# Picking the experts from the scaled weights, and loading and splitting the first weights in halves

### What is the reference?

```python
logits = jnp.mean(x, axis=1) @ Wr + br
routing_weights = jax.nn.softmax(logits, axis=-1)
capacity = float(math.ceil(N * CAPACITY_FACTOR / E))
expected_loads = routing_weights.sum(axis=0) * (N / B)
scale = jnp.where(expected_loads > capacity, capacity / expected_loads, 1.0)
routing_weights = jax.nn.softmax(routing_weights * scale, axis=-1)
...
top_w, top_i = jax.lax.top_k(rw_tok, K)          # K = 2
top_w = jax.nn.softmax(top_w, axis=-1)
h = jax.nn.gelu(jnp.einsum('nd,edf->enf', xf, W1) + b1[:, None, :], approximate=False)
y = jnp.einsum('enf,efd->end', h, W2) + b2[:, None, :]
...
out = _layer_norm(out + x, gamma, beta)
```

### Which lines change?

The scale becomes a minimum: the scaled weight is min(weight, CAP / N), one operation for eight. The picks are made from these scaled weights, ahead of the second softmax, which now follows the copy of the indices. Each expert's W1 is loaded by two transfers of 256 KB, each with a semaphore; the rounding waits for each half and the low part is subtracted by halves. The W1 products of a block run over the high part of both halves first (4 matmuls), then over the low part (2), and in the first group each waits for its own half.

```diff
-            for e, pick in enumerate(picks):
-                sp.dma_start(W1raw[:, e * DC:(e + 1) * DC, :], W1_d[bass.ds(pick, 1), :, :].rearrange("o (c p) f -> p (o c) f", p=P)).then_inc(s_w1[e], 16)
+                for c in range(DC):
+                    sp.dma_start(W1raw[:, e * DC + c, :], W1_d[bass.ds(pick, 1), c * P:(c + 1) * P, :].rearrange("o p f -> p (o f)")).then_inc(s_w1[e * DC + c], 16)
...
             for e in range(TOP):
-                act.wait_ge(s_w1[e], 16)
                 for c in range(DC):
+                    act.wait_ge(s_w1[e * DC + c], 16)
                     nc.scalar.copy(W1h[:, e, c, :], W1raw[:, e * DC + c, :]).then_inc(s_W1h, 1)
...
-            act.wait_ge(s_W1l, TOP)
+            act.wait_ge(s_W1l, TOP * DC)
...
             softmax(R(1), 0, NX, R(2))
 
-            me.link(nc.vector.tensor_scalar(R(3), R(2), float(N), None, ALU.mult))
-            me.link(nc.vector.reciprocal(R(4), R(3)))
-            me.link(nc.vector.tensor_scalar(R(4), R(4), CAP, None, ALU.mult))
-            me.link(nc.vector.tensor_scalar(R(5), R(3), CAP, None, ALU.is_gt))
-            me.link(nc.vector.tensor_scalar(R(6), R(3), CAP, None, ALU.is_le))
-            me.link(nc.vector.tensor_tensor(R(4), R(4), R(5), ALU.mult))
-            me.link(nc.vector.tensor_tensor(R(4), R(4), R(6), ALU.add))
-            me.link(nc.vector.tensor_tensor(R(7), R(2), R(4), ALU.mult))
-            softmax(R(7), 1, NX, R(8))
-
+            me.link(nc.vector.tensor_scalar(R(7), R(2), CAP / N, None, ALU.min))
+
+            left_of = R(7)
             for e in range(TOP):
-                me.link(nc.vector.tensor_reduce(rs[0:1, 4 + e:5 + e], R(8), AX, ALU.max))
-                me.link(nc.vector.tensor_scalar(R(9), R(8), S(4 + e), float(NX), ALU.is_lt, ALU.mult))
+                me.link(nc.vector.tensor_reduce(S(12 + e), left_of, AX, ALU.max))
+                me.link(nc.vector.tensor_scalar(R(9), left_of, S(12 + e), float(NX), ALU.is_lt, ALU.mult))
                 me.link(nc.vector.tensor_tensor(R(9), R(9), iota[0:1, 0:NX], ALU.add))
                 me.link(nc.vector.tensor_reduce(rs[0:1, 6 + e:7 + e], R(9), AX, ALU.min))
-                me.link(nc.vector.tensor_scalar(R(10), iota[0:1, 0:NX], S(6 + e), -2.0, ALU.is_equal, ALU.mult))
-                me.link(nc.vector.tensor_tensor(R(8), R(8), R(10), ALU.add))
+                if e == 0:
+                    me.link(nc.vector.tensor_scalar(R(10), iota[0:1, 0:NX], S(6), -2.0, ALU.is_equal, ALU.mult))
+                    me.link(nc.vector.tensor_tensor(R(11), R(7), R(10), ALU.add))
+                    left_of = R(11)
             nc.vector.tensor_copy(pick_i[0:1, :], rs[0:1, 6:6 + TOP]).then_inc(s_pick, 1)
+            softmax(R(7), 1, NX, R(8))
+            me.link(nc.vector.tensor_reduce(S(4), R(8), AX, ALU.max))
+            me.link(nc.vector.tensor_tensor(R(8), R(8), R(10), ALU.add))
+            me.link(nc.vector.tensor_reduce(S(5), R(8), AX, ALU.max))
             softmax(rs[0:1, 4:4 + TOP], 2, TOP, rs[0:1, 8:8 + TOP])
...
             for e in range(TOP):
-                dve.wait_ge(s_W1h, (e + 1) * DC)
-                nc.vector.tensor_tensor(W1l[:, e, :, :], W1raw[:, e * DC:(e + 1) * DC, :], W1h[:, e, :, :].bitcast(fp32),
-                                        ALU.subtract).then_inc(s_W1l, 1)
+                for c in range(DC):
+                    dve.wait_ge(s_W1h, e * DC + c + 1)
+                    nc.vector.tensor_tensor(W1l[:, e, c, :], W1raw[:, e * DC + c, :], W1h[:, e, c, :].bitcast(fp32),
+                                            ALU.subtract).then_inc(s_W1l, 1)
...
-                    if first and f == 0:
-                        pe.wait_ge(s_W1l, e + 1)
                     wait_from(pe, s_gelu, TOP * FC * i + k - 3)
                     step = 0
-                    for c in range(DC):
-                        for w, v in ((W1h, hTh), (W1h, hTl), (W1l, hTh)):
+                    for ready, parts in ((s_W1h, ((W1h, hTh), (W1h, hTl))), (s_W1l, ((W1l, hTh),))):
+                        for c, (w, v) in itertools.product(range(DC), parts):
+                            if first and f == 0:
+                                pe.wait_ge(ready, e * DC + c + 1)
                             last = mm(bank[k % 4][:, 0:n], w[:, e, c, f * P:(f + 1) * P], v[:, c, 0:n],
                                       start=(step == 0), stop=(step == 3 * DC - 1))
```

More of the change, by code:

```diff
@@ L1 @@
+import itertools
 import concourse.bass as bass
@@ L373, in gnn_ffn_kernel @@
             sem(n) for n in ("s_mcol", "s_logit", "s_e", "s_pick", "s_wt", "s_wb", "s_lg"))
-        s_w1, s_w2 = ([sem(f"{n}_{e}") for e in range(TOP)] for n in ("s_w1", "s_w2"))
+        s_w1 = [sem(f"s_w1_{n}") for n in range(TOP * DC)]
+        s_w2 = [sem(f"s_w2_{e}") for e in range(TOP)]
         s_b12, s_b2c, s_wtop = sem("s_b12"), sem("s_b2c"), sem("s_wtop")
```

### What did one profiled run look like?

One profiled execution on the slowest core, in us unless ns is written; L12 is line 12 of the kernel. 1 busy time (PEld: TensorE's weight loads), 2 busy tenths in 40 slices (PEclk: granted clock), 3 DMA queues, 4 the chain that ended last, 5 costly groups with the idle time before them and its releaser, 6 DMA issues.

```text
span 1660.9 us, 32372 instructions
## 1 busy us (share of the span) xinstructions
PE 1439.6 (87%) x8047; PEld 1150.2 (69%) x8047; DVE 1310.4 (79%) x4726; ACT 636.0 (38%) x1659; POOL 1114.3 (67%) x870
## 2 busy tenths in 40 slices
PE   5999967888988888799999999999835959999996
PEld 4777745555555566688788888888722439999996
DVE  6888878798898877887888888879624967777876
ACT  6777542222222222233333333333311655444443
POOL 5111138888888888888888888888882213666776
PEclk9999969799999989899999999999977979999998
DMA  9930066676666666677777767777668930000000
GB/s 293 410 125 0 1 190 93 86 108 89 87 90 89 88 91 87 98 99 102 100 103 100 102 99 103 101 102 102 93 74 246 332 118 1 25 25 25 25 25 28
DMA packets 161777, 172.67 MB, mean 104 GB/s; under 512 B 16053, under 2 KB 155746, under 8 KB 161672
## 3 DMA queue, kind: packets, MB, share of 16 engines
q0 software_dynamic: 78336, 71.34, 37.3%
q1 hardware_dynamic: 81472, 98.40, 17.9%
q10 hardware_dynamic: 1864, 1.85, 0.4%
HBM read 61.20 MB, written 110.32 MB: 103 GB/s over the span
## 4 chain that ended last, share of the span: by engine, by line
DMA 26%; PE 25%; issue 14%; DVE 8%; POOL 7%; DVEq 1%; ACT 1%; POOLq 1%; SPq 1%; ACTq 0%
DMA sums_d<-arena,rows_to 25%; PE bank L1848 8%; PE bank L1835 8%; POOL sums_d L670 7%; PE bank L1794 2%; DVE h L1279 1%; DVE h L1278 1%; DVE hT L1227 1%; PE bank L1715 1%; PE bank L1726 1%; PE bank L1693 1%; PE bank L1796 1%; DVE hT L1232 1%; PE bank L1786 1%; DVE hT L1224 1%
## 5 line engine op out<-in xcount | busy, mean ns | idle before, releaser
L670 POOL DMA_INDIRECT sums_d<-arena,rows_to x544 | 851.7, 1566 | 189.4 <-issue 101.3
L1693 PE MATMUL bank<-arena,hT 128*128 128x256 f32 x1088 | 279.9, 404 | 7.7 <-DMA arena<-table_d 7.7
L940 ACT COPY arena<-bank 128x512 f32<-128x512 f32 x272 | 159.4, 586 | 312.1 <-PE bank L1693 294.1
L637 POOL TENSOR_TENSOR rstd<-var,half_power 128x1 f32<-128x1 f32 (+2 forms) x87 | 62.4, 718 | 274.3 <-ACT var L869 139.8
L1693 PEld LDWEIGHTS bank<-arena,hT 128*128 128x128 f32 x1088 | 212.3, 204 | 37.0 <-issue 7.9
L931 ACT COPY hT<-bank 128x512 f32<-128x512 f32 x136 | 79.8, 586 | 296.6 <-PE bank L1683 296.6
L1703 PE MATMUL bank<-h,hT 128*128 128x294 f32 (+2 forms) x480 | 144.4, 398 | 49.6 <-DVE h L1259 45.4
L1683 PEld LDWEIGHTS bank<-hT 128*128 128x128 f32 x1088 | 147.7, 200 | 48.2 <-issue 32.8
L1683 PE MATMUL bank<-hT 128*128 128x128 f32 x1088 | 153.2, 286 | 15.5 <-issue 9.7
L1279 DVE TENSOR_SCALAR h<-iota,hT 128x128 f32<-128x128 f32 x441 | 163.4, 372 | 0.0
L1227 DVE TENSOR_SCALAR hT<-iota,edge 128x128 f32<-128x128 f32 x544 | 156.4, 376 | 0.0
(11 more groups left out here) (246 smaller groups left out, 3049.1 us busy)
## 6 DMA issues: line engine op xcount, KB each, us to landing
sums_d<-hT SPq DMA_DIRECT2D x40, 640.0 KB, 11.7
arena<-sums_d SPq DMA_DIRECT2D x96, 256.0 KB, 4.1
arena<-table_d SPq DMA_DIRECT2D x136, 128.0 KB, 2.4
sums_d<-arena,rows_to POOLq DMA_INDIRECT x544
h<-table_d SPq DMA_DIRECT2D x54, 128.0 KB, 3.1
out_dram<-edge SPq DMA_DIRECT2D x12, 512.0 KB
table_d<-h SPq DMA_DIRECT2D x6, 896.0 KB, 4.2
x<-in_x_dram SPq DMA_DIRECT2D x5, 896.0 KB
```

The source lines that it names most:

```text
L670: pool.indirect_dma_start(out=sums_d[j], out_offset=bass.IndirectOffsetOnAxis(ap=rows_to[:, n, j:j + 1], axis=0), in_=sums[:, n * K + j, : ...
L940: nc.scalar.copy(sums[:, n * K + 2 * c:n * K + 2 * c + 2, :], bank[2 + c][:, :].rearrange("p (k n) -> p k n", n=D)).then_inc(s_sums, 1)
L1693: last = mm(bank[2 + c][:, (j % 2) * D:(j % 2 + 1) * D], mixT[:, n % 2, j, :], window[:, n * K + (j if gathered else 0), :], start=True, s ...
```

### How long did it take before?

| what | value |
|---|---|
| time, median of 3 runs | 1662.89 us (1662.52 to 1663.53) |
| profiled execution, time / span | 1662.51 us / 1660.9 us |
| PE busy over the span | 1439.6 us (87%) |
| 1350 to 1360 us: PE busy, granted clock | 0.43 of 10 us, 0.50 |
| 1360 to 1370 us: PE busy, granted clock, DMA | 3.84 of 10 us, 0.50, 236 GB/s |
| 1370 to 1380 us: PE busy, granted clock | 10.00 of 10 us, 0.86 |
| 1380 to 1420 us: PE busy, granted clock | 40.00 of 40 us, 1.00 |
| 1420 to 1661 us: PE busy, granted clock | 227.66 of 241 us, 0.98 |
| start to start of two W1 products, up to 1372.85 us / after it | 0.43 us / 0.23 us |
| start to start of two GELUs in the first group | 1.24 us |
| the waits of PE from 1350 to 1385 us | 8.5 us for L1459, 5.7 us for L1464, 1.5 us for L1424 |

### Did it help?

About level: a run takes 0.21% less time than it did.

| | before | changed |
|---|---|---|
| time, median of 22 runs | 1662.80 us (1660.59 to 1664.68) | 1659.38 us (1657.67 to 1661.82) |
| ratio, with 95% interval | | 0.9979 [0.9973, 0.9986] |
| span of the profiled execution | 1660.9 us | 1657.9 us |

The kernel is 3.4 us faster (2.3 to 4.5 us by the interval). The medians are those of the comparison, in which both kernels ran side by side.

The account below looks back on a forecast made before the run. TensorE stands still for the serial path to the first W1 product, then is nearly always busy. Savings of 3.1 + 1.9 + 0.6 = 5.6 us, less 0.6 given back, net 5.0, gave 1657.9 us, range 1655.9 to 1660.6.

Parts of the forecast that it names:

- the 5.0 of the sum: Whole kernel: first W1 product 5.6 us earlier, 0.6 us lost before the fifth block, net gain 5.0 us.
- The new routing chain brings 3.1 us: From scaling to copy of the indices: one step replaces 2.87 us, two more steps remain, indices out 3.1 us earlier.
- what moved behind the picks fits into the load's time: After the copy of the indices: about 3.2 us of moved steps fit into the 5.4 us until W1 lands.
- the first product follows the landing 1.9 us sooner: From W1's landing to the first product: one rounding of 0.57 us replaces 2.54 us, saving about 1.9 us.
- The first half lands 0.6 us before the whole: Load of W1: the first half should land about 0.6 us before the whole transfer would.
- Given back before the fifth block: Fifth block of W1 products: TensorE waits for the first GELU, losing 0.1 to 1.1 us, 0.6 in the sum.
- The clock stays low and costs 6.8 us: First group's other 34 W1 products: clock stays at 0.50, costing 6.8 us, giving 1664.7 us; no separate chance given.
- What the path loses comes off the end: Serial path before the first W1 product: TensorE is nearly gapless afterwards, so time saved there should shorten the whole kernel.

Follow-up runs that it names:

- the whole second part alone: Changed kernel with the routing chain of before put back, keeping half transfers, split by halves and new product order: 1663.29 us, ratio 1.0003 [0.9994, 1.0012].

### Why was the prediction right, and which of its terms were off?

Forecast were 1657.9 us, a range of 1655.9 to 1660.6, and a chance of 0.84 that the kernel gets over 0.2% faster. Measured were 1659.38 us against 1662.80, a ratio of 0.9979 [0.9973, 0.9986]: inside the range and on the forecast side, with 3.4 us a smaller gain than the 5.0 of the sum. The ratio lies just beyond 0.2%, and its interval reaches to both sides of that mark, so that the kernel is over 0.2% faster is likely and not shown.

**The main cause of the measured gain** is the shorter serial path in front of the first W1 product, at which TensorE stood still, cut short by a new stop of 1.68 us before the fifth block of W1 products, which needs the PSUM bank that the first GELU frees. Counted from the column sum of the mean, the first product came 6.13 us earlier (15.60 to 9.47 us): 3.11 from the shorter chain, 1.24 from the earlier landing of the first half of W1, 1.78 from rounding and multiplying by halves. The first GELU came only 2.11 us earlier (20.90 to 18.79 us), and the first W2 product 4.36 us earlier (29.47 to 25.11 us). From there to the end both kernels take the same (280.29 and 280.25 us). That the first GELU, and no longer the first product, sets how early the first W2 product comes was shown by moving ScalarE's table load of 1.28 us into idle time: the first product stayed, the first GELU and the first W2 product came 1.24 and 1.26 us earlier, and the kernel took 1655.75 us, where the kernel before took 1662.12 beside it. That is 3.6 us less than the changed kernel's median, more than these 1.26 us; what the rest is was not found out.

Step by step:

- *The new routing chain brings 3.1 us, and what moved behind the picks fits into the load's time.* Right. The indices were ready 3.11 us earlier. With this part alone the first product and the first W2 product came 2.90 and 3.11 us earlier and the kernel took 1658.76 us (before: 1662.12).
- *With rounding and products by halves the first product follows the landing 1.9 us sooner.* Right: 0.76 us instead of 2.54, that is 1.78.
- *The first half lands 0.6 us before the whole.* Mis-sized: 1.24 us. From the first issue to the first rounding 2.70 us passed (1358.55 to 1361.25) instead of 3.94 (1360.26 to 1364.20). The 0.6 had been taken from the distance of the two experts' landings, 1.3 us for 512 KB, but those two were issued within 0.98 us and took about 4 us each, so they ran partly at the same time. The Trainium skill, "DMA: Bandwidth & Descriptors", section "Anatomy of one DMA — SWDGE (gpsimd) path", gives a fixed part of about 2.0 us and a part of bytes / 436e9 for a DMA issued by GpSimd; an estimate by that page is 0.60 us for 256 KB. For these transfers, issued by SyncE and with others beside them, the traces have 1.24 us between a landing of 256 KB and one of 512 KB, and the measurement decides.
- *Given back before the fifth block, which waits for the first GELU: 0.6 us, since the first GELU moves by at most 3.1 us and less with two more issues.* The mechanism was right and the size was not: the stop was 1.68 us. The bounds given for it were 0.1 to 1.1 us. The first GELU came only 2.11 us earlier, at the late end of what was allowed for. It waits for the rounding of the second W2, and that W2 was issued 0.84 us later after the first issue (3.60 instead of 2.76 us) and landed about a microsecond later after it (its rounding began 10.31 us after the first issue, not 9.32). And TensorE was ready 0.5 us sooner than assumed, because it had started sooner. With W1 in whole transfers again and all the rest of the change kept, the stop vanished and the first W2 product came 0.74 us earlier than in the changed kernel, though the first product came 1.21 us later. So the half transfers, taken alone, cost more than they brought; the gain of the second part of the change lies in rounding and multiplying by halves. With the whole second part alone and the old chain, the first W2 product still came 1.14 us earlier, but the kernel took 1663.29 us, a ratio of 1.0003 [0.9994, 1.0012]: no gain that can be seen.
- *The clock stays low and costs 6.8 us* (the way to the other side): did not come. The granted clock was 0.62 from 1360 to 1370 us and 1.00 from 1370 to 1380, and the W1 products took the step from 0.43 to 0.23 us about 5.7 us after the first of them, against 6.1 before.
- *What the path loses comes off the end.* In local time, counted from the column sum to the first W2 product, yes. The sum with measured terms is 6.13 - 1.68 - 0.09 (the eight blocks took that much longer besides the stop) = 4.36 us, which lies inside the measured 2.3 to 4.5. The first half's landing brought 0.6 us more than forecast and the stop took 1.1 us more, so that part of the closeness to the forecast is two errors that offset each other. The difference between 4.36 us and the median gain of 3.4 us was not pinned down. The column sum began anywhere from 1349.87 to 1352.54 us in six traces of kernels that do the same up to there, and the runs of the kernel before reach from 1660.59 to 1664.68 us. Whether the changed program has a lasting cost in the part ahead stays open, as medians and traces differ both ways: with the new chain alone the medians differ by 3.4 us for a local 3.1, with the table loaded early by 6.4 for 5.6, with W1 in whole transfers by 4.1 for 5.1, and the kernel with the halves alone has a median 1.2 us higher for a local gain of 1.1.

The table load has a rule of its own. The Trainium skill, "ScalarE: Activation LUTs", section "What ACT_TABLE_LOAD costs", has about 1.28 us for the load and 1.38 us for a drain with it. The trace agrees with the load (1.28 us). No drain of that size shows: the load began 0.02 us after the W2 rounding had ended (1368.86 + 1.16 and 1370.04), the GELU started at its end (1371.33), and with the load out of the way the GELU began 1.05 us after the rounding had begun instead of 2.47, that is 1.42 us sooner. The same page's section "Table sets: the hidden batching unit" says that cheap functions such as copy stand in every set; the trace agrees, since the W2 roundings behind the early load needed no other.

### What carries over to other kernels?

An earlier start is worth only as much as the next wait lets through: in the kernel before, the fifth block began 2.4 us after the first GELU had ended, and whatever the first product gained over the GELU beyond that came back as a stop. So before a transfer is split to start sooner, follow the transfers queued behind it up to their first user, and see who waits for that one. And a table load that lies between the last input and the first use can be pulled into idle time by a tiny instruction of the same function, which moved the first W2 product by 1.26 us here.

### What did the runs show of the hardware?

The low clock (0.50 granted from 1367.0 to 1372.4 us in the kernel before, 1.00 from 1373 to 1376) does not always last equally long. After the first W1 product the distance between products fell from 0.43 to 0.23 us after 6.1 us in the kernel before, after about 5.7 us in four others, and after 3.9 us in the one with the early table load, though in all of them TensorE had done only the same six small matmuls between the graph layer and this product. What makes the difference was not looked into. The step shows in the starts of neighbouring products, first in the changed kernel (0.41 us apart, then 0.24), then in the one with the early table load (0.38, then 0.23):

```profile
1367.27 0.58 PE L1839 MATMUL bank<-hTh,W1h 128*128 128x512 f32 x1
...
1367.68 0.40 PE L1839 MATMUL bank<-hTl,W1h 128*128 128x512 f32 x1
...
1367.92 0.40 PE L1839 MATMUL bank<-hTh,W1h 128*128 128x512 f32 x1
```

```profile
1363.92 0.54 PE L1841 MATMUL bank<-hTh,W1h 128*128 128x512 f32 x1
...
1364.30 0.39 PE L1841 MATMUL bank<-hTl,W1h 128*128 128x512 f32 x1
...
1364.53 0.63 PE L1841 MATMUL bank<-hTh,W1l 128*128 128x512 f32 x2
```

Where no stop follows, it stays in the time: the eight blocks took 13.87 us with the step after 6.1 us, and 13.66 and 13.69 us in the two kernels with the step after 5.7 us. Before a stop it is swallowed: with the early table load the first four blocks ended 0.83 us sooner, and the stop was 1.26 us instead of 0.4.

Four transfers of 256 KB were not as fast as two of 512 KB. SyncE took 1.91 us to issue the four and 0.98 us for the two. Counted from the first issue, the last rounding of W1 released by a DMA began after 5.29 us with two (1365.55 - 1360.26) and after 6.48 us with four, as this row of the changed kernel shows:

```profile
1365.03 0.62 ACT L1035 CAST W1h<-hid 128x512 fp32r<-128x512 f32 x1 [0.29 <-DMA hid<-in_L_ffn_W_dram]
```
